# Attention with a mask: three quarters of the mask added by a matmul, one quarter by GpSimd, heads in batch order

**Trace summary.** How to read it: one execution, slowest core, us unless ns; L and a number is a source line. 1 busy time by engine, 2 the same in 40 slices (tenths; PEclk the granted TensorE clock), 3 DMA queues, 4 the chain that set the end, 5 groups by cost and what they waited for, 6 DMA issues and landing times. The chain is left out here.

```text
span 4702.9 us, 101565 instructions
## 1 busy us (share of the span) xinstructions
PE 4425.5 (94%) x34769; PEld 3247.9 (69%) x34769; DVE 2715.4 (58%) x7217; ACT 2684.7 (57%) x3823; POOL 2058.6 (44%) x1876
## 2 busy tenths in 40 slices
PE   7887999999999999999999998899999996999998
PEld 6765888888888888888888886555555553444443
DVE  4544777777777777777777775322221124644443
ACT  4444888888888888888888886211111111221221
POOL 6663666666666666666666664100000001222220
PEclk9998999999999999999999998999999997999999
DMA  5779777777777777777777765111110003000000
GB/s 205 241 233 323 250 263 245 261 245 261 245 261 245 262 246 261 249 256 255 253 257 246 263 246 184 42 27 27 27 27 18 18 9 139 18 27 18 27 18 18
DMA packets 258413, 789.77 MB, mean 168 GB/s; under 512 B 85568, under 2 KB 118864, under 8 KB 182736
## 3 DMA queue, kind: packets, MB, share of 16 engines
q1 hardware_dynamic: 256976, 772.35, 49.5%
q10 hardware_dynamic: 1152, 12.98, 0.7%
HBM read 696.77 MB, written 88.48 MB: 167 GB/s over the span
## 5 line engine op out<-in xcount | busy, mean ns | idle before, releaser
L643 POOL TENSOR_TENSOR b_low<-b_probs 128x512 f16<-128x512 f32 x1536 | 1581.4, 1040 | 936.2 <-ACT b_probs L725 928.2
L652 DVE CUSTOM_DVE_ANT_0 b_scores<-b_s_bank,b_scores 128x512 f32<-128x512 f32 x2048 | 1410.7, 689 | 580.1 <-PE b_s_bank L815 511.4
L725 ACT ACTIVATE b_probs<-b_t_bank 128x512 f32<-128x512 f32 x2048 | 1213.9, 593 | 319.5 <-PE b_t_bank L809 319.4
L718 ACT ACTIVATE b_scores<-b_scores,b_shift 128x1024 f32<-128x1024 f32 x1024 | 1168.5, 1141 | 19.2 <-DVE b_lifted L657 19.2
L807 PE MATMUL b_s_bank<-b_kst,b_qst 128*128 128x512 f32 x2046 | 988.6, 483 | 23.1 <-DMA b_mask<-mask 12.5
L809 PE MATMUL b_t_bank<-b_ident,b_scores 128*128 128x128 f32 x6144 | 1002.9, 272 | 0.0
L809 PEld LDWEIGHTS b_t_bank<-b_ident,b_scores 128*128 128x128 f32 x6144 | 797.6, 140 | 143.8 <-issue 0.4
L795 PE MATMUL b_o_bank<-b_vh,b_probs 128*128 128x99 bf16 x8192 | 890.6, 208 | 1.3 <-POOL b_low L643 1.3
L796 PE MATMUL b_o_bank<-b_vh,b_low 128*128 128x66 bf16 x8192 | 862.4, 193 | 0.0
L815 PE MATMUL b_s_bank<-b_mask,b_mask_diag 128*128 128x512 fp8e4 x2046 | 779.3, 381 | 0.0
L795 PEld LDWEIGHTS b_o_bank<-b_vh,b_probs 128*128 128x128 bf16 x8192 | 712.0, 97 | 1.7 <-POOL b_low L643 1.7
(11 more groups left out here) (202 smaller groups left out, 4143.3 us busy)
## 6 DMA issues: line engine op xcount, KB each, us to landing
b_scores<-in_fside SPq DMA_DIRECT2D x512, 1024.0 KB, 5.2
b_qst<-q SPq DMA_DIRECT2D x128, 256.0 KB, 8.4
b_kst<-k SPq DMA_DIRECT2D x128, 256.0 KB, 9.0
q<-a_parts SPq DMA_DIRECT2D x32, 512.0 KB, 5.2
k<-a_parts SPq DMA_DIRECT2D x32, 512.0 KB, 9.2
v<-a_v_out ACTq DMA_DIRECT2D x8, 1584.0 KB, 5.2
b_vh<-v SPq DMA_DIRECT2D x32, 396.0 KB, 12.5
a_x_in<-in_x SPq DMA_DIRECT2D x8, 1024.0 KB, 6.3
```

The costliest lines, as they stand in the source:

```text
L643: pool.tensor_tensor(low[par][:, c, :], probs[par][:, c, :], top[par][:, c, :], ALU.subtract).then_inc(pool_low, 1)
L652: dve.tensor_tensor_reduce(scores[w][:, cols], s_bank[c % SB][:, :], scores[w][:, cols], -1.0, 3.0e38, ALU.add, ALU.min, chunk_min[w % 2][ ...
L718: act.activation(scores[w][:, cols], scores[w][:, cols], ACT.Exp, bias=shift[w][:, 0:1], scale=-1.0).then_inc(exp_done, 1)
L725: act.activation(probs[w % 2][:, c, :], t_bank[c][:, :], ACT.Copy).then_inc(copied, 1)
```

**Old kernel.**

| what | value |
|---|---|
| time, median of 3 runs | 4704.63 us (4704.07 to 4709.07) |
| profiled execution: its own time / its span | 4704.73 us / 4702.9 us |
| TensorE clock granted, mean | 0.976 |
| busy over the span: PE, DVE, ACT, POOL | 94%, 58%, 57%, 44% |
| 1000 to 2000 us (all attention), busy: PE, DVE, ACT, POOL | 996.33, 776.71, 877.56, 637.82 us |
| 1000 to 2000 us: clock, DMA share, DMA rate | 1.00, 0.76, 252 GB/s |

**Computes.**

```python
scores = jnp.einsum('bhqd,bhkd->bhqk', q / math.sqrt(HEAD_DIM), k)
scores = scores + attention_bias          # (2, 16, 2048, 2048) float32
scores = jnp.where(src_mask, -jnp.inf, scores)   # (2, 1, 2048, 2048), the same for all heads of a batch
probs = jax.nn.softmax(scores, axis=-1)
ctx = jnp.einsum('bhqk,bhkd->bhqd', probs, v)
```

**Change tried.** The mask is stored in two parts. Of each 512 keys the first 384 stay 8-bit floats and are added by the matmul, which now has 384 columns. The last 128 are stored as bfloat16, already multiplied by -1e30, and GpSimd adds them into the bias tile before VectorE reads it: one add per tile on a view of 4 x 128 elements per partition, five tiles ahead of GpSimd's subtractions. The heads are taken batch by batch (all 16 of batch 0, then of batch 1) where they alternated between the batches, so one batch's mask is held at a time; the next batch's is loaded in four groups during the last head. GpSimd's loop of attention is written out, and one gate semaphore of SP is shared by all stages.

```diff
@@ project_phase, VectorE
-                dve.tensor_copy(mask8[:, part, :], mask_in[:, part, :], saturate=False).then_inc(mask_turned, 1)
+                groups = mask_in[:, part, :].rearrange("p (c k) -> p c k", k=BANK)
+                dve.tensor_copy(mask8[:, part, :].rearrange("p (c k) -> p c k", k=BY_PE), groups[:, :, 0:BY_PE],
+                                saturate=False).then_inc(mask_turned, 1)
+                dve.tensor_scalar(mask_add[:, part, :].rearrange("p (c k) -> p c k", k=BANK - BY_PE),
+                                  groups[:, :, BY_PE:BANK], MASKED, None, ALU.mult).then_inc(mask_turned, 1)
...
+MASK_AHEAD = 5
+BY_PE = 384
@@ attention_phase
-        mask = [sb(f"b_mask{b}", [P, NQ, S], F8) for b in range(B)]
+        mask = sb("b_mask", [P, NQ, NCK * BY_PE], F8)
+        mask_add = sb("b_mask_add", [P, NQ, NCK, BANK - BY_PE], BF16)
...
@@ SP
+                    if batch_ends and q % U == U - 1:
+                        wait_apart(sp, masked, hd * NQ + q + 1, sp_gate)
+                        load_mask(sp, b + 1, q + 1 - U, q + 1, group_mask[q // U])
...
@@ GpSimd
-            with pool.Fori(0, TILES // 2) as n:
-                for par in range(2):
-                    for c in range(1, NCK):
-                        pool.wait_ge(copied, n * (2 * NCK) + (par * NCK + c + 1))
-                        pool.tensor_tensor(low[par][:, c, :], probs[par][:, c, :], top[par][:, c, :], ALU.subtract
-                                           ).then_inc(pool_low, 1)
+            def add_mask(t):
+
+                q, b, w = t % NQ, t // (H * NQ), t % RING
+                if t == 0:
+                    pool.wait_ge(first_mask, 32)
+                if t // NQ % H == 0 and (q % U == 0 and t or t == 1):
+                    pool.wait_ge(group_mask[q // U], 32 * (b + 1))
+                pool.wait_ge(bias_loaded[w], (t // RING + 1) * 16)
+                rest = scores[w].rearrange("p (c k) -> p c k", k=BANK)[:, :, BY_PE:BANK]
+                pool.tensor_tensor(rest, rest, mask_add[:, q, :, :], ALU.add).then_inc(masked, 1)
+
+            for t in range(MASK_AHEAD):
+                add_mask(t)
+            for t in range(TILES):
+                if t + MASK_AHEAD < TILES:
+                    add_mask(t + MASK_AHEAD)
+                for c in range(1, NCK):
+                    pool.wait_ge(copied, t * NCK + c + 1)
+                    pool.tensor_tensor(low[t % 2][:, c, :], probs[t % 2][:, c, :], top[t % 2][:, c, :], ALU.subtract
+                                       ).then_inc(pool_low, 1)
@@ VectorE
                 cols = slice(c * BANK, (c + 1) * BANK)
+                if c == 0:
+                    dve.wait_ge(masked, t + 1)
                 wait_apart(dve, qk_done, t * NCK + c + 1, dve_gate)
@@ TensorE
-                    pe.matmul(s_out[:, :], mask_diag[:, :], m_in, start=False, stop=True).then_inc(qk_done, 1)
+                    pe.matmul(s_out[:, 0:BY_PE], mask_diag[:, :], m_in, start=False, stop=True).then_inc(qk_done, 1)
```

More of the change, by code:

```diff
@@ L100, in make_identity, with project_phase @@
                        pattern=[[-1, P]], channel_multiplier=1).then_inc(s_ident, 1)
-def project_phase(nc, S, B, io, xada_dram, ada_dram, q2_dram, k2_dram, v_dram, mask8_dram):
+def project_phase(nc, sp_gate, S, B, io, xada_dram, ada_dram, q2_dram, k2_dram, v_dram, mask8_dram, mask_add_dram):
     NC = S // CH
@@ L120, in project_phase @@
     mask8_tiles = mask8_dram.rearrange("(n s p) k -> n p s k", s=NS, p=P)
+    mask_add_tiles = mask_add_dram.rearrange("(n s p) k -> n p s k", s=NS, p=P)
     with ExitStack() as ctx:
@@ L155, in project_phase @@
         mask_in = sb("a_mask_in", [P, NS, S], U8)
-        mask8 = sb("a_mask8", [P, NS, S], F8)
+        mask8 = sb("a_mask8", [P, NS, S - S // 4], F8)
+        mask_add = sb("a_mask_add", [P, NS, S // 4], BF16)
         with nc.sbuf_tensor("a_w_ada", [P, KD, 2 * D], F32) as w_ada:
@@ L178, in project_phase @@
         mask_loaded, mask_turned, mask_stored = sem("a_mask_loaded"), sem("a_mask_turned"), sem("a_mask_stored")
-        sp_gate, dve_gate = sem("a_sp_gate"), sem("a_dve_gate")
+        dve_gate = sem("a_dve_gate")
         N_NORM = 2 * NS + 2 + NS
@@ L225, in _ @@
                     if j == 2:
-                        wait_apart(sp, mask_turned, (n + 1) * NS, sp_gate)
+                        wait_apart(sp, mask_turned, (n + 1) * (2 * NS), sp_gate)
                         sp.dma_start(mask8_tiles[n], mask8[:, :, :].bitcast(BF16)).then_inc(mask_stored, 16)
+                        sp.dma_start(mask_add_tiles[n], mask_add[:, :, :]).then_inc(mask_stored, 16)
                         if n + 1 < N:
@@ L233, in _ @@
             sp.wait_ge(v_stored, 16 * N)
-            sp.wait_ge(mask_stored, 16 * N)
+            sp.wait_ge(mask_stored, 32 * N)
         @block.gpsimd
@@ L356, in turn_mask @@
                     if n:
-                        wait_apart(dve, mask_stored, n * 16, dve_gate)
-                dve.tensor_copy(mask8[:, part, :], mask_in[:, part, :], saturate=False).then_inc(mask_turned, 1)
+                        wait_apart(dve, mask_stored, n * 32, dve_gate)
+                groups = mask_in[:, part, :].rearrange("p (c k) -> p c k", k=BANK)
[3 more added lines that the diff above has]
+                                  groups[:, :, BY_PE:BANK], MASKED, None, ALU.mult).then_inc(mask_turned, 1)
             def split_values(n):
@@ L512, with attention_phase @@
 LIFT = 20 * math.log(2.0)
-def attention_phase(nc, S, B, io, q2_dram, k2_dram, v_dram, mask8_dram, ctx_dram):
+def attention_phase(nc, sp_gate, S, B, io, q2_dram, k2_dram, v_dram, mask8_dram, mask_add_dram, ctx_dram):
     assert B == 2
@@ L532, in attention_phase @@
     mask_rows = mask8_dram.rearrange("(b q p) k -> b p q k", b=B, p=P)
+    mask_add_rows = mask_add_dram.rearrange("(b q p) k -> b p q k", b=B, p=P)
     q_rows = q2_dram.rearrange("t (n r) k -> n t r k", r=HD)
@@ L562, in attention_phase @@
         zeroed, ident_ready = sem("b_zeroed"), sem("b_ident_ready")
-        first_mask, group_mask = sem("b_first_mask"), sem("b_group_mask")
-        mask_loaded = [sem(f"b_mask_loaded{b}") for b in range(B)]
+        first_mask = sem("b_first_mask")
+        group_mask = [sem(f"b_group_mask{g}") for g in range(NG)]
+        masked = sem("b_masked")
         head_loaded = [sem(f"b_head_loaded{i}") for i in range(2)]
@@ L572, in attention_phase, with load_head @@
         inverted, o_scaled, ctx_ready = sem("b_inverted"), sem("b_o_scaled"), sem("b_ctx_ready")
-        sp_gate, dve_gate = sem("b_sp_gate"), sem("b_dve_gate")
-        def load_head(queue, h, b):
+        dve_gate = sem("b_dve_gate")
+        def load_head(queue, b, h, side):
             row = b * H + h
@@ L578, in load_head, with load_mask @@
                 rows = slice(HD * r, HD * (r + 1))
-                queue.dma_start(qst[b][rows, :].bitcast(F32), q_rows[row, Q_PARTS[r]]).then_inc(head_loaded[b], 16)
-                queue.dma_start(kst[b][rows, :].bitcast(F32), k_rows[row, K_PARTS[r]]).then_inc(head_loaded[b], 16)
-            queue.dma_start(vh[b].rearrange("p (c s) v -> p c (s v)", s=NS), v_rows[b, h]).then_inc(head_loaded[b], 16)
+                queue.dma_start(qst[side][rows, :].bitcast(F32), q_rows[row, Q_PARTS[r]]).then_inc(head_loaded[side], 16)
+                queue.dma_start(kst[side][rows, :].bitcast(F32), k_rows[row, K_PARTS[r]]).then_inc(head_loaded[side], 16)
+            queue.dma_start(vh[side].rearrange("p (c s) v -> p c (s v)", s=NS), v_rows[b, h]
+                            ).then_inc(head_loaded[side], 16)
+        def load_mask(queue, b, q0, q1, loaded):
+            queue.dma_start(mask[:, q0:q1, :].bitcast(BF16), mask_rows[b][:, q0:q1, :]).then_inc(loaded, 16)
+            queue.dma_start(mask_add[:, q0:q1, :, :].rearrange("p q c k -> p q (c k)"), mask_add_rows[b][:, q0:q1, :]).then_inc(loaded, 16)
         block = ctx.enter_context(nc.Block())
@@ L586, in _ @@
         def _(sp):
-            load_head(sp, 0, 0)
-            sp.dma_start(mask[0][:, 0:1, :].bitcast(BF16), mask_rows[0][:, 0:1, :]).then_inc(first_mask, 16)
+            load_head(sp, 0, 0, 0)
+            load_mask(sp, 0, 0, 1, first_mask)
             for w in range(U):
                 sp.dma_start(scores[w][:, :], bias_tiles[w]).then_inc(bias_loaded[w], 16)
-            sp.dma_start(mask[0][:, 1:U, :].bitcast(BF16), mask_rows[0][:, 1:U, :]).then_inc(group_mask, 16)
+            load_mask(sp, 0, 1, U, group_mask[0])
             for w in range(U, RING):
                 sp.dma_start(scores[w][:, :], bias_tiles[w]).then_inc(bias_loaded[w], 16)
-            sp.dma_start(mask[0][:, U:, :].bitcast(BF16), mask_rows[0][:, U:, :]).then_inc(mask_loaded[0], 16)
-            sp.dma_start(mask[1][:, :, :].bitcast(BF16), mask_rows[1]).then_inc(mask_loaded[1], 16)
+            for g in range(1, NG):
+                load_mask(sp, 0, g * U, (g + 1) * U, group_mask[g])
             def store(g, par):
@@ L599, in store, with head @@
```

(59 more changed lines are left out.)

**After the run.** Faster: a run takes 1.2% less time than it did.

| | before | after |
|---|---|---|
| time, median | 4704.88 us (4704.07 to 4709.07, 4 runs) | 4650.26 us (4645.39 to 4653.95, 4 runs) |
| span of the profiled execution | 4702.9 us | 4646.6 us |
| clock granted, mean | 0.976 | 0.976 |

The ratio is 0.9882, with a 95% interval from 0.9864 to 0.9899: 55 us less, of the 91 us forecast. The predicted range, 4588 to 4675 us, holds it.

What follows compares the result with a forecast made beforehand. The prediction took TensorE to set the pace of attention, with GpSimd nearly full but below it. From 4704.6 us it took 109 for columns, added 15 for VectorE and 3 for bias waits: 4614 us, range 4588 to 4675 us.

Steps and rivals of the forecast that it cites:

- the 91 us forecast: Whole kernel: from 4704.6 us, 109 us less for columns, 15 and 3 us back, giving 4614 us.
- The 109 us of columns: TensorE in attention: a 384-column mask matmul saves 0.053 us per step, 109 us over 2,048 steps.
- GpSimd's add: GpSimd in attention: the add takes 1.040 to 1.388 us, making 4.16 to 4.51 us of a 4.55 us tile.
- the slower outcome: GpSimd in attention: add about 1.9 us, 5.02 us per tile, 133 us added, 4838 us; chance of slower 0.10.
- VectorE's share, "I count 15": VectorE's longest turns, once per four tiles, stall TensorE more when steps shorten: 15 us come back.
- 27 as the most: Upper limit of that return: up to 0.21 us less left to each of 128 long VectorE turns, 27 us.
- Waits for bias, 3 us: GpSimd's add in attention: the bias tile must land several tiles early; only rare waits, about 3 us in all.
- Three tiles: Bias loads in attention: three tiles lie between, so waits for the added tensor are rare.
- The 5.1 us that the prediction took for a landing: Bias loads in attention: a 1 MB load lands after about 5.1 us.
- allowed 18: Losses set against the 109 us: 15 us at VectorE's long turns and 3 us of waits for bias.

**Why the prediction was right, and short by 36 us.**

**The main cause.** The change is 55 us faster because TensorE sets the pace of attention and its mask matmul is a quarter shorter. An undisturbed step went from 1.187 to 1.134 us. With the matmul put back at 512 columns and all else of the change kept, the kernel took 4716.5 us, 0.2% more than before; with the shorter matmul alone it took 4633.5 us, 1.6% less. Batch order, smaller mask loads and the add together gain nothing.

**The 109 us of columns: right.** 0.053 us per step was read from the distance between the mask matmul and its successor; 908 steps that nothing else touches lost it to within 0.6 us in sum.

**GpSimd's add: right.** 1.04 to 1.39 us were expected from the nearest rows, 1.167 were measured, and GpSimd's 4.29 us per tile stay below TensorE's 4.58. So the slower outcome, an add of 1.9 us, did not come.

**VectorE's share, "I count 15": the step that failed, in size.** 39 us were handed back there. The steps behind each fourth tile, where VectorE scales and sums four tiles' contexts, lost 25.7 us; the prediction had worked out 27 as the most and then taken about half of it with no row to say so. A stretch in which VectorE runs without a wait has a length of its own, so most of what TensorE saves beside it is lost. The other 13.6 us were not in the sum: where VectorE's subtraction falls between two chunks (0.69 us more), it needs 1.22 us for what TensorE now does in 1.13, and with two score banks that shows at the ends of tiles and heads. At 1.19 us a step this hardly showed. The shorter matmul alone, without any add, hands back 34.7 us at the same places. With the scaling and summing done on a quarter of the columns (three quarters of the contexts are left out), the steps behind the fourth tiles got back 35.5 us; with the subtraction halved as well, the ends of tiles and heads lost 2.2 us where they had lost 14.0; and with the add four tiles ahead besides, the kernel took 4592 us.

Of the 25.7 us, 4 have another cause. At the turn of VectorE's loop, behind every eighth tile, the step takes 1.66 us in the change, with the matmul put back at 512 columns and with the add four tiles ahead, and 1.60 us in both kernels without the add. What in the change lengthens it was not isolated; VectorE's added wait for GpSimd is one candidate.

**Waits for bias, 3 us: too few.** They cost 6.4 us of TensorE. Three tiles, the prediction said, lie between the load and the add. The program puts the add ahead of the subtractions of an earlier tile, and in the trace GpSimd came to it 11.6 us (median) after the load was issued, two and a half tiles. The 5.1 us that the prediction took for a landing are the length of a row in which two issues, 4.8 us apart, are merged (x2). That the number was nearly right is luck. The page of the kernel before has the landing as its last figure, a median:

```profile
b_scores<-in_fside SPq DMA_DIRECT2D x512, 1024.0 KB, 5.2
```

The median hides the late ones: of the seven bias loads issued from 1490 to 1520 us before, the quickest landed after 4.8 us, the middle one after 4.9 and the last one, issued right behind the next head's q, k and v, after 14.4; in the change such a load took 14.6 us (median over the heads), so GpSimd waited for it in every head but the last. With the add four tiles ahead instead of five GpSimd came to it 16.1 us after the issue, and the steps of TensorE that had lost the 6.4 us were ordinary.

**Not in the sum at all:** a later start of the stage (2.6 us), and 3.7 us behind it, which differ by as much between traces of kernels that are the same there (1814.3 and 1818.1 us in both kernels without the add). Against the 109 us, 52.7 were missing between the spans: 39.3 where VectorE sets the pace, 6.4 at the waits for bias, these 2.6 and 3.7, and 0.6 in the other steps. The prediction had allowed 18.

**What to carry to other kernels.**

A cut on the engine that sets the pace is worth its full size only in the steps where that engine alone decides. Before summing, list the stretches in which the next engine runs without a wait: there most of the saving was lost here (21.6 of at most 27 us with the shorter matmul alone), and a stretch that hardly showed at the old period can show at the new one. Work handed to an in-order engine ahead of its urgent work must not wait longer for its data than the urgent work can be late; looking less far ahead can be the faster choice. The load to reckon with is the slowest that recurs (14.4 us here), not the median (4.9 us).

**What the runs showed of the hardware.**

GpSimd's add on a strided view in place, 4 x 128 float32 elements with bfloat16, took 1.167 us, less than its four contiguous all-float32 adds of 512 elements in later stages of the same trace (1.275 to 1.463 us). Whether the types, the stage or the engine's neighbours make the difference was not isolated. The Trainium skill, "GPSIMD Engine Reference", section 3.1, gives 4497 ns for an add of 2,048 float32 elements; a quarter is an estimate of 1.12 us; in this trace the strided add lies 4% above it and the contiguous all-float32 ones 13% to 30%.

The step at the turn of VectorE's loop is 0.17 us longer than the same step in mid-loop before (1.598 to 1.425 us), and 0.35 us longer when VectorE's work there is light (1.585 to 1.235 us, add four tiles ahead). The Trainium skill, "Advanced Engine Details and Errata", section "Control Flow Timing", gives about 108 ns for a compare and branch; no run here takes the branch apart from the rest of the loop's turn.
